# Moving three pieces of side work in a four-layer fp32 attention kernel: an add, GpSimd's leftovers, and the row sums

## The chip, the cores and the metric

The kernel runs on one core of a Trainium2 chip. The metric is the device time in microseconds of one execution. Lower is better. Besides the times there is a profile of one execution, a trace of every instruction on every engine.

## What is computed

The input is x, of shape (4, 64, 64, 128), float32. Four layers follow each other:

```python
x = L0(x)   # two 3x3 convolutions, a gate, causal attention over the 4096 pixels of an image
x = L1(x)   # channel attention (below)
x = L2(x)   # pair block (below)
x = L3(x)   # channel attention again, with its own gamma

def L1(x, gamma):                       # 256 rows of 2048 positions a batch, after a 2x2 regrouping
    energy = einsum("bci,bcj->bij", q, q)
    energy = energy / (d[:, :, None] * d[:, None, :])      # d: the norms of the positions
    attn = softmax(energy, axis=-1)                        # 2048 x 2048 a batch
    return gamma * einsum("bcj,bij->bci", q, attn) + xs

def L2(pair, ...):
    left = pair @ W_left + b_left + pair @ W_eq + b_eq
    right_sum = sum(pair @ W_right + b_right, axis=2)      # over a row of the image
    out = (left * right_sum * sigmoid(pair @ W_gate + b_gate)) @ W_out + b_out
    return layer_norm(out + pair, ln_scale, ln_bias)
```

## The kernel before

The program has two stages. The first is layer 0 (up to about 1240 us in the profile); the change does not touch it. The second runs the eight attention layers, y = 0 to 7, one for each batch of L1 and L3, in the order `LAYERS = [(1, 0), (1, 1), (3, 0), (3, 1), (1, 2), (1, 3), (3, 2), (3, 3)]` (kind, batch). The pair block L2 has no layer of its own: layers 1, 2, 5 and 6 *host* it, each for the batch whose L1 was finished in the layer before, in between their own work. Words below: a *hosting layer* is one of these four.

An attention layer is cut into 32 tiles, t = 0 to 31 (n counts the tiles of all layers): two halves of the queries, 16 tiles of 128 keys each. For a tile, each engine has a fixed program, written out by hand:

- TensorE computes the tile's energies (`energy(n)`, twelve or six 512-column matmuls, or transposes of tiles that are known already by symmetry; some tiles need none), and two tiles later multiplies the exponentials with the values (`apply(n - 2)`, L526 to L528 with tiles `pg,t_planes`, twelve matmuls). fp32 products are made of three matmuls on a high and a low part of each operand.
- ScalarE takes the exponential from PSUM (L1029, or L1017, L1023 to L1033 where parts are copied), and then rounds it into the *high part* Ph (L1039), which waits for `apply(n - 2)`.
- VectorE subtracts, for the *low part* Pl (L1493, `pg<-pexp,pg`). It also transposes blocks in squares (L1293), which SyncE sends on by DMA.
- GpSimd keeps some tiles for later (L1600).

Around this stand *items*, in two lists: `turns_first(n)` before, and `turns_last(n)` behind the apply. They matter here:

- `pt` (tiles 6, 8, 10, 12, 14, 17, 20, 23): four transposes of the batch into PSUM (L778); VectorE subtracts for its low part (L1352). `lg`, one tile later: left and gate matmuls (reading `th`, `tl`); VectorE L1309 and L1313 multiply, GpSimd L1612 makes the low part.
- `oo` (tiles 9, 11, 13, 15, 17, 20, 23, 26, 27): the output matmul of one group, and four transposes (L792) of the output `ot_sb` of the group before, into the second bank. For that group VectorE then runs `layer_norm`: the add of the transposed output onto the batch in SBUF (L1319), statistics (L1322, L1328), and the centring (L1333); GpSimd's `scale_norm` follows with L1617, L1619, L1623 and L1625.
- `z` (tile 28, and tile 2 of the next layer): TensorE broadcasts the softmax scales (L533), VectorE scales the sums (four L1254) and adds one half of the rows onto the batch (two L1258), GpSimd the other half (`add_rows`, two L1606).
- `qt` (tiles 22, 28, 30, 2) and `rd` (tiles 30, 0, 4) prepare the next layer: transposes (L748), VectorE's low part of them (L1213), GpSimd's inverse norms (L1585), a broadcast (L533) and the normalised batch (L1223).
- `ra` (tile 5): the sums over image rows, from partial sums that VectorE reduces in `sum_rows` (L1265).

The energies and items share two pairs of PSUM banks in turn. So each waits, in `pair_free`, until the readers of the item *two before it* in the list are through: for an `oo` these are ScalarE's copy and the add L1319 (`pe.wait_ge(S["z2_ready"], GROUPS * y + i)`), for a `z` the scalings L1254, for a `qt` the second L1213. In the list, the item two before `pt` of tiles 12 and 14, before `lg` of tile 18 and before `z` of tile 28 is an `oo`; two before the energy of tile 29 stands `z`, and two before that of tile 30 the `qt` of tile 28.

At the middle and at the end of a layer the sums in PSUM are copied out (`evacuate`: two copies by ScalarE, two by VectorE, L1302); the apply that begins the next half waits for them.

Of the kernel before, what the change touches and what calls it, by code (L numbers as in the profile page):

```python
# [16 lines left out]
CHUNK = 512  # L17
# [11 lines left out]
GROUPS = 8  # L29
# [80 lines left out]
LAYERS = [(1, 0), (1, 1), (3, 0), (3, 1), (1, 2), (1, 3), (3, 2), (3, 3)]  # L110
NL = len(LAYERS)
# [19 lines left out]
def batch(y):  # L131
    return LAYERS[y][1]


def hosted(y):

    return batch(y - 1) if 1 <= y < NL and LAYERS[y - 1][0] == 1 else None
# [60 lines left out]
def turns_first(n):  # L198

    y, t = divmod(n, PER)  # L200
    items = []
    if 1 <= y < NL:
        items += [("rd", y, 1)] if t == 0 else [("qt", y, 3)] if t == 2 else [("rd", y, 2)] if t == 4 else []
    if y + 1 < NL:
        items += [("rd", y + 1, 0)] if t == 30 else []
    if y < NL and t == 28:
        items.append(("z", y, 0))
    if y < NL and hosted(y) is not None:
        items += [("ra", hosted(y), 0)] if t == 5 else []
        if t - 1 in L2_START:  # L210
            items.append(("lg", hosted(y), L2_START.index(t - 1)))
        if t in L2_START:
            items.append(("pt", hosted(y), L2_START.index(t)))
    return items


def turns_last(n):

    y, t = divmod(n, PER)
    items = []  # L220
    if y >= 1 and t == 2:
        items.append(("z", y - 1, 1))
    if y < NL and hosted(y) is not None:
        items += [("rb", hosted(y), 0)] if t == 5 else []
        if t in OUT_STEP:
            items.append(("oo", hosted(y), OUT_STEP.index(t)))
    if y + 1 < NL and t in QT_STEP:
        items.append(("qt", y + 1, QT_STEP.index(t)))
    return items
# [11 lines left out]
PAIR = {item: 2 * (n % 2) for n, item in enumerate(ORDER)}  # L241
# [3 lines left out]
def build_program(nc, x, W1, b1, W2, b2, Wq, bq, Wk, bk, Wv, bv, W3, b3, gamma1,  # L245
# [3 lines left out]
    with ctx:  # L249
# [3 lines left out]
        def sem(name):  # L253
            return ctx.enter_context(nc.semaphore(name))
# [54 lines left out]
        with ExitStack() as two:  # L309
# [3 lines left out]
            XTb = [sb("xt_a", [P, N]), sb("xt_b", [P, N])]  # L313
# [4 lines left out]
            d2, rd, gz = sb("d2", [P, KT]), sb("rd", [P, KT]), sb("gz", [P, KT])  # L318
# [46 lines left out]
        S = {n: sem(n) for n in names_a + names_b}  # L365
# [794 lines left out]
        def _(dve):  # L1160
# [99 lines left out]
            def sum_rows(y, i):  # L1260

                for q in (2 * i, 2 * i + 1):
                    dve.wait_ge(S["x_pool"], 4 * y + q + 1)
                    dve.wait_ge(S["x_dve"], 4 * y + q + 1)
                    red(xpart[:, q, :], XTb[batch(y) % 2][:, q * 8 * C:(q + 1) * 8 * C].rearrange("p (w k) -> p k w", k=C), AX.X, ALU.add).then_inc(S["xs_ready"], 1)  # L1265
# [29 lines left out]
            def evacuate(h):  # L1295
                dve.wait_ge(S["ap_mm"], KT * (h + 1))
                if h % 2 == 0:
                    dve.wait_ge(mirror_sent[3], TURNED_STEP * (h // 2 + 1))
                if h >= 1:
                    dve.wait_ge(S["x_dve"], 2 * h)  # L1300
                for q in range(2, 4):
                    nc.vector.tensor_copy(stash[:, q], psum[:, 4 + q, :]).then_inc(S["stash_dve"], 1)  # L1302
# [9 lines left out]
                dve.wait_ge(S["sg_ready"], n + 1)  # L1312
                stt(ug[:], sg[:], 1.0, ug[:], ALU.add, ALU.mult).then_inc(S["g_ready"], 1)  # L1313

            def layer_norm(b, f, pair):
                n = GROUPS * b + f
                dve.wait_ge(S["ot_mm"], n + 1)
                z = XTb[b % 2][:, f * CHUNK:(f + 1) * CHUNK]
                tt(z, psum[:, pair + 1, :], z, ALU.add).then_inc(S["z2_ready"], 1)  # L1319
                dve.wait_ge(S["z2_ready"], n + 1)  # L1320
                for h in range(H2G):
                    ins = nc.vector.bn_stats(st[:, f % 2, h, :], z[:, h * C:(h + 1) * C])  # L1322
                ins.then_inc(S["st_ready"], 1)
                dve.wait_ge(S["st_ready"], 2 * n + 1)
                if f >= 2:
                    dve.wait_ge(S["eps_ready"], n - 1)
                for h in range(H2G):
                    ins = nc.vector.bn_aggr(mv[:, f % 2, h, :], st[:, f % 2, h, :])  # L1328
                ins.then_inc(S["st_ready"], 1)
                dve.wait_ge(S["st_ready"], 2 * n + 2)  # L1330
                for h in range(H2G):
                    zh = z[:, h * C:(h + 1) * C]
                    ins = stt(zh, zh, mv[:, f % 2, h, 0:1], ln_s[:], ALU.subtract, ALU.mult)  # L1333
                ins.then_inc(S["centred_ready"], 1)

            def turn(item):
                kind, y, i = item
                pair = PAIR[item]
                if kind == "qt":
                    positions_low(y, 2 * i, pair)  # L1340
                    positions_low(y, 2 * i + 1, pair + 1)
                elif kind == "rd":
                    normalise(y, i, pair)
                elif kind == "z":
                    scale_half(y, i, pair)
                elif kind == "ra":
                    dve.wait_ge(S["ra_mm"], y + 1)
                    nc.vector.tensor_copy(rsum[:], psum[:, pair, 0:H]).then_inc(S["rs_ready"], 1)
                elif kind == "pt":
                    n = GROUPS * y + i  # L1350
                    dve.wait_ge(S["th2_ready"], n + 1)
                    tt(TL[:], psum[:, pair, :], TH[:].bitcast(F32), ALU.subtract).then_inc(S["tl2_ready"], 1)  # L1352
                elif kind == "lg":
                    left_scaled(y, i, pair)
                elif kind == "oo" and i >= 1:
                    layer_norm(y, i - 1, pair)

            elu_min(0)
            elu_min(1)
# [121 lines left out]
            for n in range(NT + 3):  # L1481
                y, t = divmod(n, PER)
                if t == 0 and y >= 1:
                    scale_factors(y - 1, 1)
                if t == 27 and y < NL:
                    scale_factors(y, 0)
                for item in turns_first(n):
                    turn(item)
                if n % KT == 1 and n > 1:
                    evacuate(n // KT - 1)  # L1490
                if n < NT:
                    dve.wait_ge(S["ph_ready"], n + 1)
                    tt(Pl[:, n % 2], pexp[:, n % 2], Ph[:, n % 2].bitcast(F32), ALU.subtract).then_inc(S["pl_ready"], 1)  # L1493
                    turn_squares(n)
                if n == 0:
                    pixels_out(NG - 1)
                for item in turns_last(n):
                    turn(item)
                if t == 30 and y < NL and LAYERS[y][0] == 1:
                    sum_rows(y, 0)  # L1500
                if t == 2 and y < NL and hosted(y) is not None:
                    sum_rows(y - 1, 1)


        @block.gpsimd
        def _(gp):
# [80 lines left out]
            def normalised_low(y, i):  # L1587

                for q in QUARTERS[i]:
                    gp.wait_ge(S["xnh_ready"], 8 * y + 2 * q + 1)  # L1590
                    xs = slice(q * CHUNK, (q + 1) * CHUNK)
                    tt(XNL[:, 0, xs], xn[:, 2 * q % 4], XNH[:, 0, xs].bitcast(F32), ALU.subtract).then_inc(S["xnl_pool"], 1)
# [9 lines left out]
            def add_rows(y, i):  # L1602
                for q in range(2):
                    gp.wait_ge(S["scaled_ready"], 8 * y + 4 * i + 2 * q + 1)
                    xv = xtv(batch(y))[:, 0, (2 * i + q) * CHUNK:(2 * i + q + 1) * CHUNK]
                    tt(xv, stash[:, q], xv, ALU.add).then_inc(S["x_pool"], 1)  # L1606

            def gated_low(b, f):
                n = GROUPS * b + f
                gp.wait_ge(S["gh_ready"], n + 1)  # L1610
                gp.wait_ge(S["o_mm"], n)
                tt(Gl[:], ug[:], Gh[:].bitcast(F32), ALU.subtract).then_inc(S["gl_ready"], 1)  # L1612
# [18 lines left out]
            for n in range(NT + 3):  # L1631
                if n < NT:
                    keep_tiles(n)
                for kind, k, i in turns_first(n) + turns_last(n):
                    if kind == "rd":
                        normalised_low(k, i)
                    elif kind == "z":
                        add_rows(k, i)
                for kind, k, i in turns_first(n - 1) + turns_last(n - 1):
                    if kind == "qt" and i >= 1:  # L1640
                        inverse_norm(k, i - 1)
                    elif kind == "oo" and i >= 1:
                        scale_norm(k, i - 1)
                    elif kind == "lg":
                        gated_low(k, i)


POOL_IDENT = 2
# [41 lines left out]
```

## Time and profile before

| what | value |
|---|---|
| time, median of 3 runs | 2615.92 us (2606.42, 2615.92, 2616.18) |
| the profiled execution | 2606.85 us, of which the trace's span is 2605.1 us |
| TensorE shown busy | 2520.6 us, 97% of the span |
| VectorE, ScalarE, GpSimd busy | 1456.9, 1230.9, 450.4 us |
| TensorE's granted clock | mean 0.993; full level in every slice of the page after the first stage |

A busy TensorE is not TensorE at its peak, since matmuls overlap each other, and the ends shown are modelled. What an engine loses is seen from the starts of its instructions.

### The profile page before, as it was taken

Reading aid. Unit: us, or ns where it says so; the run is one execution under the profiler, and the core shown is the slowest. Engines: PE = TensorE matmul, PEld = TensorE weight load, DVE = VectorE, ACT = ScalarE, POOL = GpSimd, SP = SyncE. Lnnn points to the kernel's source line nnn. Section 1 sums busy time; section 2 is a strip of 40 time slices with the busy share of each in tenths; the row PEclk is TensorE's granted clock in tenths of the full one; section 3 lists DMA queues with packets and bytes.
Section 4 is the critical chain, followed back from the end, with each engine's and each line's share of the span. In section 5 each row is a group of like instructions: output and inputs, shape, how many; then the busy total and the mean of one; then the engine's idle time right before and its main releaser. Section 6 shows DMA issues by size and latency. Waiting matters only on the chain. (4 is left out here: it accounts for less than half of the span.)

```text
span 2605.1 us, 33958 instructions
## 1 busy us (share of the span) xinstructions
PE 2520.6 (97%) x12584; PEld 1803.9 (69%) x12584; DVE 1456.9 (56%) x2307; ACT 1230.9 (47%) x2022; POOL 450.4 (17%) x415
## 2 busy tenths in 40 slices
PE   8999999999999999987999999999999999999998
PEld 6765556655665556543788778778888877777886
DVE  3355534555355634556437677675364667767744
ACT  3233443344333442345465555564655646546554
POOL 3111001100011001001002252351020114414301
PEclk9999999999999999998999999999999999999999
DMA  3000000000000000300221301404325032041141
GB/s 97 21 25 13 25 13 25 25 25 13 25 25 25 13 13 17 81 13 9 41 45 17 62 5 17 66 17 81 49 67 79 1 50 33 1 63 19 43 71 33
DMA packets 428930, 88.71 MB, mean 34 GB/s; under 512 B 343008, under 2 KB 428768, under 8 KB 428768
## 3 DMA queue, kind: packets, MB, share of 16 engines
q1 hardware_dynamic: 428768, 86.55, 16.7%
q8 instruction: 102, 1.67, 0.3%
q14 instruction: 60, 0.49, 0.1%
HBM read 27.78 MB, written 16.78 MB: 17 GB/s over the span
## 5 line engine op out<-in xcount | busy, mean ns | idle before, releaser
L1493 DVE TENSOR_TENSOR pg<-pexp,pg 128x1024 fp32r<-128x1024 f32 x256 | 327.4, 1279 | 440.5 <-ACT pg L1039 440.5
L1207 DVE TENSOR_REDUCE mpart<-psum 128x2 f32<-128x1024 f32 (+1 forms) x288 | 335.9, 1166 | 366.9 <-PE psum L633 290.8
L983 ACT ACTIVATE prob<-psum 128x1024 f32<-128x1024 f32 (+1 forms) x288 | 282.1, 982 | 436.8 <-PE psum L665 305.1
L1039 ACT ACTIVATE pg<-pexp 128x1024 fp32r<-128x1024 f32 x256 | 271.6, 1061 | 314.7 <-PE psum L528 313.6
L526 PE MATMUL psum<-pg,t_planes 128*128 128x512 f32 x1024 | 411.4, 402 | 2.2 <-DVE pg L1493 2.2
L528 PE MATMUL psum<-pg,t_planes 128*128 128x512 f32 x1024 | 405.0, 396 | 0.0
L527 PE MATMUL psum<-pg,t_planes 128*128 128x512 f32 x1024 | 404.7, 395 | 0.0
L526 PE MATMUL psum<-planes,w2h 128*128 128x512 f32 x576 | 261.4, 454 | 0.0
L526 PE MATMUL psum<-xn_planes 128*128 128x512 f32 x640 | 255.2, 399 | 0.4
L527 PE MATMUL psum<-xn_planes 128*128 128x512 f32 x640 | 250.4, 391 | 0.0
L528 PE MATMUL psum<-xn_planes 128*128 128x512 f32 x640 | 249.6, 390 | 0.0
L527 PE MATMUL psum<-planes,w2h 128*128 128x512 f32 x576 | 231.2, 401 | 0.0
L528 PE MATMUL psum<-planes,w2l 128*128 128x512 f32 x576 | 231.1, 401 | 0.0
L1029 ACT ACTIVATE pexp<-psum 128x1024 f32<-128x1024 f32 x128 | 131.3, 1026 | 206.5 <-PE psum L528 206.5
L526 PEld LDWEIGHTS psum<-pg,t_planes 128*128 128x128 f32 x1024 | 192.7, 188 | 47.7 <-issue 6.2
L528 PEld LDWEIGHTS psum<-pg,t_planes 128*128 128x128 f32 x1024 | 192.3, 188 | 46.3
L527 PEld LDWEIGHTS psum<-pg,t_planes 128*128 128x128 f32 x1024 | 192.6, 188 | 41.7
L526 PEld LDWEIGHTS psum<-planes,w2h 128*128 128x128 f32 x576 | 108.7, 189 | 94.2 <-issue 80.7
L633 PE MATMUL psum<-kop,qop 32*128 32x512 f32 (+1 forms) x576 | 141.7, 487 | 29.4 <-DVE mpart L1207 20.0
L691 PE MATMUL psum<-prob,vaug 128*32 128x512 f32 (+1 forms) x1152 | 157.4, 598 | 0.0
L633 PEld LDWEIGHTS psum<-kop,qop 32*128 32x128 f32 x576 | 54.2, 183 | 144.1 <-DVE mpart L1207 72.3
L665 PE MATMUL psum<-qop,kop 32*128 32x512 f32 (+1 forms) x576 | 142.4, 493 | 5.8 <-ACT prob L983 4.9
(231 smaller groups left out, 4090.2 us busy)
## 6 DMA issues: line engine op xcount, KB each, us to landing
kept<-kept SPq DMA_DIRECT2D x496, 64.0 KB, 2.3
kept<-stash SPq DMA_DIRECT2D x144, 64.0 KB, 2.3
xin<-in_x SPq DMA_DIRECT2D x32, 256.0 KB, 3.2
obuf<-in_x SPq DMA_DIRECT2D x32, 256.0 KB, 2.7
after_layer<-obuf SPq DMA_DIRECT2D x32, 256.0 KB, 2.2
xt_a<-after_layer SPq DMA_DIRECT2D x4, 1024.0 KB, 8.4
xt_b<-after_layer SPq DMA_DIRECT2D x4, 1024.0 KB, 10.5
out_x<-xt_a SPq DMA_DIRECT2D x16, 256.0 KB, 3.0
```

Source lines behind the costliest of these rows:

```text
L526: mm(o, wh, xh, start=start, stop=False)
L527: mm(o, wh, xl, start=False, stop=False)
L528: return mm(o, wl, xh, start=False, stop=stop)
L633: last = mm(psum[:, bank + a, 0:width], qop[rows_, g % 3, t * P:(t + 1) * P], kop[rows_, kslot(key), 0:width], start=True, stop=True)
L665: last = mm(psum[:, exp_bank(g, i) + a, w0:], kop[rows_, kslot(key), (t0 + a) * P:(t0 + a + 1) * P], qop[rows_, g % 3, w0:], start=True, s ...
L691: last = mm(psum[q * G32:(q + 1) * G32, bP, w0:], vaug[:, (key % VSLOTS) * TILES + q, :], prob[:, (e + q // 2) % 4, q % 2, w0:], start=n = ...
L983: a(prob[:, e % 4, :, w0:], psum[:, exp_bank(g, i):exp_bank(g, i) + 2, w0:], ACT.Exp).then_inc(S["exp_done"], 1)
L1029: a(pexp[:, n % 2], psum[:, pair:pair + 2, :], ACT.Copy if mirrored[0] else ACT.Exp, accum_out=zsum[:, ih, j:j + 1]).then_inc(S["p_ready"], 1)
L1039: a(Ph[:, n % 2], pexp[:, n % 2], ACT.Copy).then_inc(S["ph_ready"], 1)
L1207: red(mpart[:, 2 * tp:2 * tp + 2, kc], psum[:, bank:bank + 2, 0:width], AX.X, ALU.max).then_inc(S["s_drained"], 1)
L1493: tt(Pl[:, n % 2], pexp[:, n % 2], Ph[:, n % 2].bitcast(F32), ALU.subtract).then_inc(S["pl_ready"], 1)
```

## The change

Three pieces of the second stage change their place in an engine's program; nothing is added or left out.

```diff
@@ vector engine @@
-            def layer_norm(b, f, pair):
-                n = GROUPS * b + f
-                dve.wait_ge(S["ot_mm"], n + 1)
+            def add_output(b, f, pair):
+                dve.wait_ge(S["ot_mm"], GROUPS * b + f + 1)
                 z = XTb[b % 2][:, f * CHUNK:(f + 1) * CHUNK]
                 tt(z, psum[:, pair + 1, :], z, ALU.add).then_inc(S["z2_ready"], 1)
+
+            def layer_norm(b, f):
+                n = GROUPS * b + f
+                z = XTb[b % 2][:, f * CHUNK:(f + 1) * CHUNK]
                 dve.wait_ge(S["z2_ready"], n + 1)
...
                 if n % KT == 1 and n > 1:
                     evacuate(n // KT - 1)
+                for kind, b, f in turns_last(n):
+                    if kind == "oo" and f >= 1:
+                        add_output(b, f - 1, PAIR[kind, b, f])
                 if n < NT:
                     dve.wait_ge(S["ph_ready"], n + 1)
                     tt(Pl[:, n % 2], pexp[:, n % 2], Ph[:, n % 2].bitcast(F32), ALU.subtract).then_inc(S["pl_ready"], 1)
...
-                if t == 30 and y < NL and LAYERS[y][0] == 1:
-                    sum_rows(y, 0)
-                if t == 2 and y < NL and hosted(y) is not None:
-                    sum_rows(y - 1, 1)
+                if t in (0, 2) and y < NL and hosted(y) is not None:
+                    sum_rows(y - 1, t // 2)
@@ gpsimd @@
                 if n < NT:
                     keep_tiles(n)
-                for kind, k, i in turns_first(n) + turns_last(n):
-                    if kind == "rd":
-                        normalised_low(k, i)
-                    elif kind == "z":
-                        add_rows(k, i)
                 for kind, k, i in turns_first(n - 1) + turns_last(n - 1):
                     if kind == "qt" and i >= 1:
                         inverse_norm(k, i - 1)
...
                     elif kind == "lg":
                         gated_low(k, i)
+                for kind, k, i in turns_first(n) + turns_last(n):
+                    if kind == "rd":
+                        normalised_low(k, i)
+                    elif kind == "z":
+                        add_rows(k, i)
```

In the changed kernel L1319 is L1318, L1322 to L1333 are L1325 to L1336, L1352 is L1355, L1493 is L1499, and GpSimd's L1585 to L1625 are L1589 to L1629.

VectorE, tile 11 of a hosting layer, before (`xt_a` is the batch in SBUF):

```order
L1493 TENSOR_TENSOR pg<-pexp,pg 128x1024
L1293 STREAM_TRANSPOSE stash<-pexp 128x512
L1293 STREAM_TRANSPOSE kept<-pexp 128x512
L1319 TENSOR_TENSOR xt_a<-psum,xt_a 128x512
L1322 BN_STATS st<-xt_a 128x6 x4
L1328 BN_AGGR mv<-st 128x2 x4
L1333 SCALAR_TENSOR_TENSOR xt_a<-xt_a,mv,ln_s 128x128 x4
L1352 TENSOR_TENSOR tl<-psum,th 128x512
```

The same place after the change:

```order
L1318 TENSOR_TENSOR xt_a<-psum,xt_a 128x512
L1499 TENSOR_TENSOR pg<-pexp,pg 128x1024
L1293 STREAM_TRANSPOSE stash<-pexp 128x512
L1293 STREAM_TRANSPOSE kept<-pexp 128x512
L1325 BN_STATS st<-xt_a 128x6 x4
L1331 BN_AGGR mv<-st 128x2 x4
L1336 SCALAR_TENSOR_TENSOR xt_a<-xt_a,mv,ln_s 128x128 x4
L1355 TENSOR_TENSOR tl<-psum,th 128x512
```

The add stands in front of the low part; the other seven groups of each hosting layer move alike.

GpSimd, tiles 28 and 29 of a hosting layer, before (`xt_b` is the batch of the layer itself, `xt_a` the hosted one):

```order
L1606 TENSOR_TENSOR xt_b<-stash,xt_b 128x512 x2
L1617 TENSOR_SCALAR rstd<-mv 128x4
L1619 TENSOR_TENSOR rstd<-rstd,half 128x4
L1623 TENSOR_TENSOR xt_a<-xt_a,rstd 128x512
L1625 TENSOR_TENSOR xt_a<-xt_a,ln_b 128x512
L1585 TENSOR_TENSOR rd<-d,half 128x8
```

And after:

```order
L1621 TENSOR_SCALAR rstd<-mv 128x4
L1623 TENSOR_TENSOR rstd<-rstd,half 128x4
L1627 TENSOR_TENSOR xt_a<-xt_a,rstd 128x512
L1629 TENSOR_TENSOR xt_a<-xt_a,ln_b 128x512
L1610 TENSOR_TENSOR xt_b<-stash,xt_b 128x512 x2
L1589 TENSOR_TENSOR rd<-d,half 128x8
```

The last layer norm's scaling is now ahead of the row adds. This is the only place, once in each hosting layer, where GpSimd's order changes.

VectorE at the end of a layer of kind 1 and the start of the next, before, from the last tiles to the copies out of PSUM:

```order
L1213 TENSOR_TENSOR t_planes<-psum,t_planes 128x512 x2
L1265 TENSOR_REDUCE xpart<-xt_b 128x128 x2
L1493 TENSOR_TENSOR pg<-pexp,pg 128x1024
...
L1493 TENSOR_TENSOR pg<-pexp,pg 128x1024
L1293 STREAM_TRANSPOSE kept<-pexp 128x512
L1302 COPY stash<-psum 128x512 x2
```

And after:

```order
L1213 TENSOR_TENSOR t_planes<-psum,t_planes 128x512 x2
L1499 TENSOR_TENSOR pg<-pexp,pg 128x1024
...
L1499 TENSOR_TENSOR pg<-pexp,pg 128x1024
L1293 STREAM_TRANSPOSE kept<-pexp 128x512
L1265 TENSOR_REDUCE xpart<-xt_b 128x128 x2
L1302 COPY stash<-psum 128x512 x2
```

The two reductions move from tile 30 of one layer to tile 0 of the next, in front of the copies; this is so at the ends of layers 0, 1, 4 and 5.

## Rows read from the trace of the kernel before

**Rows 1.** Waits, 1240 us on: line, releaser, total us, times, longest.

```profile
PE psum L778 <- issue: 9.6, 8, 1.8
...
PE psum L526 <- DVE pg L1493: 2.2, 4, 0.6
```

**Rows 2.** Timeline, tile 11 of layer 1: start, length, instruction, [idle before, releaser].

```profile
1465.56 0.60 PE L792 MATMUL psum<-ident,ot_sb 128*128 128x128 f32 x4
...
1466.92 1.23 DVE L1493 TENSOR_TENSOR pg<-pexp,pg 128x1024 fp32r<-128x1024 f32 x1 [2.45 <-ACT pg L1039]
...
1467.62 0.40 PE L527 MATMUL psum<-xn_planes 128*128 128x512 f32 x1
...
1467.85 0.39 PE L528 MATMUL psum<-xn_planes 128*128 128x512 f32 x1
...
1469.28 0.65 DVE L1319 TENSOR_TENSOR xt_a<-psum,xt_a 128x512 f32<-128x512 f32 x1
...
1470.03 0.63 PE L778 MATMUL psum<-ident,xt_a 128*128 128x128 f32 x4 [1.79 <-issue]
```

**Rows 3.** Timeline, tile 12 of layer 1: GpSimd and VectorE.

```profile
1471.34 0.39 POOL L1617 TENSOR_SCALAR rstd<-mv 128x4 f32<-128x4 f32 x1 [1.89 <-DVE mv L1328]
...
1474.04 1.31 POOL L1625 TENSOR_TENSOR xt_a<-xt_a,ln_b 128x512 f32<-128x512 f32 x1
...
1474.64 1.80 DVE L1493 TENSOR_TENSOR pg<-pexp,pg 128x1024 fp32r<-128x1024 f32 x1 [1.62 <-ACT pg L1039]
```

**Rows 4.** Timeline, tile 18 of layer 1: TensorE.

```profile
1502.34 0.47 PE L526 MATMUL psum<-th,sqh 128*128 128x512 f32 x1 [0.16 <-issue]
```

**Rows 5.** Timeline, tile 24 of layer 1: VectorE and GpSimd.

```profile
1534.81 0.69 DVE L1313 SCALAR_TENSOR_TENSOR ug<-sg,ug 128x512 f32<-128x512 f32 x1
1534.84 1.56 POOL L1619 TENSOR_TENSOR rstd<-rstd,half 128x4 f32<-128x4 f32 x1
...
1537.60 1.30 POOL L1625 TENSOR_TENSOR xt_a<-xt_a,ln_b 128x512 f32<-128x512 f32 x1
...
1537.96 2.02 DVE L1493 TENSOR_TENSOR pg<-pexp,pg 128x1024 fp32r<-128x1024 f32 x1 [2.46 <-ACT pg L1039]
...
1538.85 2.27 POOL L1612 TENSOR_TENSOR gl<-ug,gh 128x512 fp32r<-128x512 f32 x1
```

**Rows 6.** Timeline, tiles 28 to 30 of layer 1 (PEld: weight loads).

```profile
1553.14 1.09 PE L533 MATMUL psum<-ident,gz 128*128 128x128 f32 x8 [1.04 <-DVE xt_a L1319]
...
1554.03 0.38 DVE L1328 BATCH_NORM_AGGREGATE mv<-st 128x2 f32<-128x6 f32 x4
...
1555.50 2.48 DVE L1254 TENSOR_TENSOR stash<-stash,psum 128x512 f32<-128x512 f32 x4
...
1556.26 2.59 POOL L1606 TENSOR_TENSOR xt_b<-stash,xt_b 128x512 f32<-128x512 f32 x2 [2.63 <-DVE stash L1254]
...
1557.89 2.11 DVE L1258 TENSOR_TENSOR xt_b<-stash,xt_b 128x512 f32<-128x512 f32 x2
1558.03 0.42 PEld L835 LDWEIGHTS psum<-ident,kept 128*128 128x128 f32 x4 [0.25 <-DVE stash L1254]
...
1559.92 1.22 DVE L1493 TENSOR_TENSOR pg<-pexp,pg 128x1024 fp32r<-128x1024 f32 x1
...
1561.05 1.28 DVE L1213 TENSOR_TENSOR t_planes<-psum,t_planes 128x512 fp32r<-128x512 f32 x2
...
1562.70 0.60 PE L835 MATMUL psum<-ident,kept 128*128 128x128 f32 x4
...
1565.14 1.06 PE L533 MATMUL psum<-ident,rd 128*128 128x128 f32 x8 [0.46 <-POOL rd L1585]
```

**Rows 7.** Timeline, end of layer 1 and start of layer 2.

```profile
1573.29 3.91 DVE L1265 TENSOR_REDUCE xpart<-xt_b 128x128 f32<-128x1024 f32 x2
...
1586.10 1.29 DVE L1302 COPY stash<-psum 128x512 f32<-128x512 f32 x2 [2.04 <-PE psum L528]
...
1589.52 0.48 PE L526 MATMUL psum<-pg,t_planes 128*128 128x512 f32 x1
```

## What was predicted

> **What bounds the kernel now.** I read the page first: the span is 2605.1 us, TensorE is shown busy for 97% of it, and after the convolution stage, which ends near 1240 us, its clock is at the full level to the end. So in the eight attention layers time can only come from gaps on TensorE. I then asked for TensorE's waits from 1240 us on, and read the timeline around each of them. Two things are to be seen there. First, the gaps lie in the four layers that host a batch of the pair block (1, 2, 5 and 6), and each of those layers shows the same gaps at the same tiles, so one is worked out and multiplied by four; its times below are those of layer 1. Second, an idle time as printed is 0.16 us too small: a 512-column matmul is shown 0.39 us long, but the next one starts 0.23 us after it [rows 2].
>
> The gaps of one hosting layer, with that 0.16 us added:
>
> - Tiles 12 and 14, transposes L778: eight waits of 9.6 us in all [rows 1], so 2.4 us a layer plus 0.32, 2.72 us. The page names no releaser. The timeline does: the PSUM pair of L778 is that of the output item two items before, and its reader is the add L1319, which ends at 1469.28 + 0.65 = 1469.93, while L778 starts at 1470.03 [rows 2].
> - Tile 18, first gate matmul: 0.16 + 0.16 = 0.32 us [rows 4], again just after an L1319.
> - Tile 24, an apply that waits for its low part: 2.2 us over four [rows 1], so 0.55 + 0.16 = 0.71 us.
> - Tile 28, broadcasts L533 of the scales, released by L1319: 1.04 + 0.16 = 1.20 us. Just behind it the energy of tile 29 waits 0.25 us for the four scalings L1254 [rows 6].
> - Tile 30, broadcasts L533 of the inverse norms, released by GpSimd: 0.46 + 0.16 = 0.62 us [rows 6].
>
> **The change, part by part.** No instruction is added or taken away; 32 adds, four groups of GpSimd work and four pairs of reductions change places. None of them issues a DMA.
>
> *The add goes in front of the low part.* At tile 11 VectorE idles 2.45 us before the low part L1493, waiting for ScalarE's high part [rows 2]. The transposes L792 that the add reads are done at 1465.56 + 0.60 = 1466.16, so the add runs to about 1466.85, before the low part starts at 1466.92. The new wait therefore holds nothing up: the low part, the block transposes behind it and the DMAs that SyncE sends for those stay where they are. Both the high part and the L792 follow the same apply, so this holds at the other seven tiles within a tenth or two, except tile 23, where the add queues behind another subtraction and makes the low part about 0.3 us late; its reader comes two tiles later. If that cover were gone it would cost 0.3 us a layer. In return TensorE has its PSUM pair three microseconds earlier, at 1466.9 instead of 1469.93. The waits at tiles 12, 14 and 18 go whole: 2.72 + 0.32 = **3.04 us** a layer. What is late next at tile 13 is the subtraction L1352, and it moves up as well, since the layer norm ahead of it is shorter by its add.
>
> *Tile 24.* The low part takes 2.02 us there, from 1537.96, because GpSimd's L1625 is running [rows 5]. GpSimd is late since its L1619, at 1534.84, found VectorE's L1313 (0.69 us, from 1534.81) already running, and took 1.56 us. With the layer norm's add gone from that place GpSimd is at most a tenth earlier: a tie for the order of these two. Won, the gap of 0.71 us goes; lost, it stays. I take the middle, **0.35 us**, and keep 0 and 0.71 for the range.
>
> *Tiles 27 to 30.* The wait of 1.20 us for the add goes. But VectorE has the same work to do before tile 29, and it is earlier only by the add and its hand-over, 0.7 us: the scalings L1254 then end at 1555.50 + 2.48 - 0.7 = 1557.28. So tile 29's energy starts at about 1557.33 instead of 1558.03, and only 0.70 us of 1.20 + 0.25 is kept.
>
> Here GpSimd's new order comes in. Its chain of the last layer norm starts after L1328 (1554.03 + 0.38 - 0.7 = 1553.7) at about 1553.8; from L1617 to the start of L1625 it needs 1474.04 - 1471.34 = 2.70 us, and L1625 takes 1.31 [rows 3], so it holds from 1556.5 to 1557.8. Before, GpSimd was adding rows (L1606) there, beside L1254, and neither slowed the other; the row adds now come after 1557.8, just when VectorE is at its own row adds L1258 and the low part of tile 28. These do slow each other. The low part of tile 12 starts at 1474.64 while L1625 runs to 1475.35, and ends at 1476.44, 1.09 us after that end [rows 3]. The two L1258 start at 1557.89, wait for L1606 to end at 1558.85, and take 1.15 us from there, 0.55 and 0.60 [rows 6]. GpSimd's L1612 at tile 24 ends 1.14 us after the low part that held it (1539.98 to 1541.12) [rows 5]; and the engine that has waited gets in between two instructions of the other. So from 1557.8 they take turns: L1258 to 1558.35, L1606 to 1559.5, L1258 to 1560.05, L1606 to 1561.2, low part to 1562.3, then the two subtractions L1213 (1.28 us) [rows 6] to 1563.5. Tile 30's energy waits for the second of these, since that reads the PSUM pair two items before. It started at 1562.70 [rows 6]; now it starts at 1563.55, **0.85 us later** than before. GpSimd is through at 1561.2. Before, its chain of 2.70 + 1.31 us only began at 1558.85, and ended no sooner than 1562.9; so the inverse norms come at least 1.7 us earlier, and the wait of 0.62 us at tile 30 goes. From tile 28 to 30 the layer loses 0.85 - 0.62 = **0.23 us**. Bounds: if the two engines never meet, VectorE is 0.7 us early at tile 30, a gain of 0.70 + 0.62 = 1.32; if one more L1606 turn falls on VectorE's path, 1.1 us more is lost, and the stretch costs 1.35.
>
> A rule of the Trainium skill bears on these turns: "SBUF — State Buffer", section "Who interferes with whom", says that a VectorE instruction with two inputs in SBUF and a GpSimd instruction that reads SBUF exclude each other, and whichever comes second blocks fully until the first is done. The rows agree with the wait, but a released instruction then ends sooner than its full length would have it: the low part 1.09 us later where 1.23 is its length at tile 11 [rows 2, 3]. If each ran its full length after release, the turns above would be 0.14 us longer for the low part, 0.16 for each L1606 and some 0.1 for each L1258, 0.7 us in all, and the whole sum 2.8 us smaller.
>
> *Row sums in the next layer.* Two reductions of 3.91 us together leave tiles 30 and 31, where they made the low part late for nobody on TensorE, and go to tile 0 of the next layer, in front of the PSUM copies L1302 [rows 7]. VectorE idles 2.04 us there before the copies, so these start 3.91 - 2.04 = 1.87 us later, at 1587.97, and end at 1589.26. Their reader is the apply that starts at 1589.52 [rows 7]. It is hidden, with 0.26 us to spare, and with about half a microsecond more since VectorE comes earlier out of tile 31. I cost it at **nothing**; if the cover goes, each microsecond of overrun costs one, at four places. The reductions' readers come at tile 5. The row adds of GpSimd end 2.4 us later than before (1561.2 against 1558.85): VectorE's reductions wait for them far later, and so do SyncE's stores of layers 2 and 6, in the middle of the program.
>
> **Sum.** 3.04 + 0.35 - 0.23 = 3.16 us a layer, times four, 12.6 us. The profiled execution took 2606.85 us, its span and 1.75 us around it; less 12.6 that is 2594.2. The four executions shown lie two at 2606 to 2607 and two at 2616, and nothing in the change touches the stage in which TensorE's clock fell; from the median of 2615.92 the sum gives 2603.3. I cannot tell at which level the next median falls, and give the middle, **2599 us**.
>
> **The rivals.**
> - *The engines do not meet at tile 28.* For it: L1254 and L1606 ran side by side unhindered. Against: L1258 and every low part beside a GpSimd pass is lengthened. Then a layer gains 3.04 + 0.35 + 1.32 = 4.71, in all 18.8 us: 2588 or 2597.
> - *They meet harder, or full lengths count, and tile 24 is lost.* 3.04 - 1.35 = 1.69 to 3.04 - 0.93 = 2.11 a layer, 7 to 8.5 us: 2598 to 2609.
> - *The change doesn't do what it says:* L778 waits for something else, as its row names no releaser. Against it, L1319's end stands 0.10 us before L778's start. Then 2.72 x 4 of the sum is missing, 1.7 us are left: 2605 or 2614.
> - *Slower: the reductions hold the copies.* If they took twice their 3.91 us in the new place, the copies would end 3.7 us after the apply was due, and four layers would lose 0.5 us more each than they gain: about 2609 or 2618. From 3.4 us of extra time (0.26 + 3.16) it decides. Against: nothing on GpSimd reads SBUF there for long.
>
> **How the numbers follow.** Main case 0.50, engines do not meet 0.20, meet harder 0.18, no effect 0.06, slower 0.06. The range reaches from the first rival's low to the harder meeting's usual end: **2588 to 2607 us**. A measurement of this kernel can tell about 0.5%, 13 us, from no change. The main case is just at it: at one level of both medians, somewhat under half of it and the first rival pass, 0.42; with the new median on the lower level and the old on the upper nearly all do. Together: faster 0.54, within 0.5% 0.40, slower 0.06.
>
> **What would show it.** L1319's successor starts right after L792 and the low part's start does not move; L778 at tiles 12 and 14 follows its energy at 0.23 us; L533 at tile 28 loses its wait for the add; on VectorE L1258, the low part of tile 28 and L1213 stretch over 6.3 us, GpSimd's L1606 is longer than 1.31 us, and tile 30's energy waits about 1.6 us for L1213; L533 at tile 30 waits for nothing; the apply behind L1302 starts without a gap. The forecast is wrong if L1606 and L1258 keep their lengths, if L1213 ends before TensorE is there, or if L778 still waits.

## The result, and the profile after

| kernel | median us (runs) | lowest to highest | ratio to before, 95% interval |
|---|---|---|---|
| before | 2612.63 (6) | 2606.42 to 2616.18 | |
| after | 2601.77 (6) | 2597.51 to 2603.96 | 0.9953 [0.9939, 0.9968] |

The changed kernel is 0.47% faster, 10.9 us by the medians: a real gain, just under the 0.5% that I had called the least that can be told. The forecast was 2599 us.

The profiled executions tell less by their spans, 2605.1 and 2600.3 us, because TensorE's clock fell for longer in the first stage of the second one. The mean over windows of the two traces (stretch, length, TensorE busy, granted clock as a share of full, DMA) shows it, before and then after:

```profile
1180.00:1262.00 82.00, 69.97 (x402) 0.87 0.04 11
```

```profile
1180.00:1262.00 82.00, 68.49 (x374) 0.77 0.03 10
```

So I measure the second stage by itself, from the start of the first low part to the start of the last; both stand in the line of that instruction (shortest, median and longest in ns, first and last start in us), before and after:

```profile
L1493 DVE TENSOR_TENSOR pg<-pexp,pg x256: 1204/1226/2124, 1246.6 to 2589.6; 128x1024 fp32r<-128x1024 f32 x128
```

```profile
L1499 DVE TENSOR_TENSOR pg<-pexp,pg x256: 1201/1226/2332, 1255.4 to 2584.7; 128x1024 fp32r<-128x1024 f32 x128
```

The stage took 1343.0 us before and 1329.3 after: **13.7 us** less, where the sum said 12.6. This measure does not feel the first stage, and all experiments are compared by it.

TensorE's waits after the change, in the second stage (line, releaser, total us, times, longest):

```profile
PE psum L835 <- DVE t_planes L1213: 5.6, 4, 1.4
PE psum L835 <- DVE stash L1254: 2.2, 4, 0.6
PE psum L792 <- DVE t_planes L1213: 1.0, 4, 0.3
PE psum L526 <- DVE pg L1499: 0.6, 1, 0.6
```

The eight waits of L778 [rows 1] are gone, and so are those of L533 at tiles 28 and 30 [rows 6] and the one at tile 18 [rows 4]. Tile 30's energy, L835, waits for the subtractions L1213, 1.39 us as printed; tile 29's still waits for L1254. At tile 24 one wait of four is left.

The place of rows 2 after, from tile 11 of layer 1 to the transposes L778 of tile 12, in the timeline (start, length, engine, instruction):

```profile
1474.99 0.69 DVE L1318 TENSOR_TENSOR xt_a<-psum,xt_a 128x512 f32<-128x512 f32 x1 [1.74 <-PE psum L792]
...
1475.71 1.22 DVE L1499 TENSOR_TENSOR pg<-pexp,pg 128x1024 fp32r<-128x1024 f32 x1
...
1476.64 0.39 PE L528 MATMUL psum<-xn_planes 128*128 128x512 f32 x1
...
1476.87 0.60 PE L778 MATMUL psum<-ident,xt_a 128*128 128x128 f32 x4
```

The add follows the transposes L792 at once, in what used to be VectorE's idle time, and L778 follows the last matmul of the energy after 0.23 us, without a gap.

The end of layer 1 after, tiles 28 to 30, VectorE first and then GpSimd. The rows that begin at 1563.24 and 1564.44 are the second ones of the pairs in the rows ahead of them:

```profile
1559.80 2.47 DVE L1254 TENSOR_TENSOR stash<-stash,psum 128x512 f32<-128x512 f32 x4
1562.19 2.86 DVE L1258 TENSOR_TENSOR xt_b<-stash,xt_b 128x512 f32<-128x512 f32 x2
1563.24 1.80 DVE L1258 TENSOR_TENSOR xt_b<-stash,xt_b 128x512 f32<-128x512 f32 x1
1564.97 2.33 DVE L1499 TENSOR_TENSOR pg<-pexp,pg 128x1024 fp32r<-128x1024 f32 x1
1567.22 1.28 DVE L1213 TENSOR_TENSOR t_planes<-psum,t_planes 128x512 fp32r<-128x512 f32 x2
...
1561.50 1.27 POOL L1629 TENSOR_TENSOR xt_a<-xt_a,ln_b 128x512 f32<-128x512 f32 x1
1562.72 3.49 POOL L1610 TENSOR_TENSOR xt_b<-stash,xt_b 128x512 f32<-128x512 f32 x2
1564.44 1.78 POOL L1610 TENSOR_TENSOR xt_b<-stash,xt_b 128x512 f32<-128x512 f32 x1
1566.18 2.63 POOL L1589 TENSOR_TENSOR rd<-d,half 128x8 f32<-128x8 f32 x1
```

And what TensorE does there:

```profile
1562.33 0.66 PE L835 MATMUL psum<-ident,kept 128*128 128x128 f32 x4 [0.55 <-DVE stash L1254]
...
1568.56 0.66 PE L835 MATMUL psum<-ident,kept 128*128 128x128 f32 x4 [1.39 <-DVE t_planes L1213]
...
1570.43 0.82 PE L533 MATMUL psum<-ident,rd 128*128 128x128 f32 x6
```

Each instruction of the one engine ends 0.5 to 1.5 us after the one of the other that was in its way. L1258 and the low part, 2.11 and 1.22 us long before [rows 6], take 2.86 and 2.33.

### The profile page after: what moved, and what is told of

Same layout as the page of the kernel before. It is cut to its first block and busy times, and to the rows that moved or that the text cites. A ratio compares the mean times of both kernels' runs of the same rounds, so it can differ in the third digit from the quotient of the medians.

```text
span 2600.3 us, 33954 instructions
## 1 busy us (share of the span) xinstructions
PE 2526.4 (97%) x12580; PEld 1810.2 (70%) x12584; DVE 1456.2 (56%) x2307; ACT 1230.2 (47%) x2022; POOL 454.2 (17%) x415
## 5 line engine op out<-in xcount | busy, mean ns | idle before, releaser
L1499 DVE TENSOR_TENSOR pg<-pexp,pg 128x1024 fp32r<-128x1024 f32 x256 | 326.6, 1276 | 398.7 <-ACT pg L1039 397.5
L526 PE MATMUL psum<-pg,t_planes 128*128 128x512 f32 x1024 | 411.3, 402 | 0.6 <-DVE pg L1499 0.6
L526 PE MATMUL psum<-planes,w2h 128*128 128x512 f32 x576 | 261.7, 454 | 0.0
L526 PE MATMUL psum<-xn_planes 128*128 128x512 f32 x640 | 255.2, 399 | 0.4
L1029 ACT ACTIVATE pexp<-psum 128x1024 f32<-128x1024 f32 x128 | 131.3, 1026 | 206.7 <-PE psum L528 206.7
L526 PEld LDWEIGHTS psum<-pg,t_planes 128*128 128x128 f32 x1024 | 192.7, 188 | 45.9 <-issue 4.5
L526 PEld LDWEIGHTS psum<-planes,w2h 128*128 128x128 f32 x576 | 108.8, 189 | 94.4 <-issue 80.8
```

The source lines that it names most:

```text
L526: mm(o, wh, xh, start=start, stop=False)
L1029: a(pexp[:, n % 2], psum[:, pair:pair + 2, :], ACT.Copy if mirrored[0] else ACT.Exp, accum_out=zsum[:, ih, j:j + 1]).then_inc(S["p_ready"], 1)
```

## The experiments

**GpSimd's old order.** The changed kernel, but in GpSimd's program the two loops stand as before:

```diff
                     keep_tiles(n)
+                for kind, k, i in turns_first(n) + turns_last(n):
+                    ... (rd: normalised_low, z: add_rows)
                 for kind, k, i in turns_first(n - 1) + turns_last(n - 1):
...
-                for kind, k, i in turns_first(n) + turns_last(n):
-                    ... (rd: normalised_low, z: add_rows)
```

> The changed kernel with GpSimd's order put back (row adds ahead of the last layer norm's scaling); add and row sums stay moved. Measure: the time from the first low part to the last, 1343.0 us before, 1329.3 in the changed kernel. Theory (GpSimd's new order makes its row adds meet VectorE's, and so makes tile 30's energy wait 1.55 us in each hosting layer): L1606 begins beside the scalings again, the second L1213 ends some 0.3 us before TensorE arrives, the 1.55 us go, and up to 0.6 us come back at tile 30 where the inverse norms are later: 1323 to 1325.5 us. Rival (VectorE's queue at tile 28 is simply full, in whatever order GpSimd works): the wait at tile 30 stays above 1.2 us, 1328 to 1330 us. Tile 24's tie can add or take 1.5 us in either.

Measured: 2595.47 us, median of 4 runs, ratio 0.9935 [0.9918, 0.9952]; second stage 1325.4 us, 3.9 us less than the changed kernel's. Its waits at the end of a layer:

```profile
PE psum L835 <- DVE stash L1254: 2.2, 4, 0.6
PE psum L533 <- POOL rd L1589: 1.7, 4, 0.4
```

Tile 30's energy no longer waits, and the broadcast of the inverse norms does so again. In the timeline of layer 1, VectorE and then GpSimd:

```profile
1555.34 2.09 DVE L1258 TENSOR_TENSOR xt_b<-stash,xt_b 128x512 f32<-128x512 f32 x2
1557.36 1.21 DVE L1499 TENSOR_TENSOR pg<-pexp,pg 128x1024 fp32r<-128x1024 f32 x1
1558.49 1.28 DVE L1213 TENSOR_TENSOR t_planes<-psum,t_planes 128x512 fp32r<-128x512 f32 x2
...
1553.71 2.56 POOL L1610 TENSOR_TENSOR xt_b<-stash,xt_b 128x512 f32<-128x512 f32 x2 [1.90 <-DVE stash L1254]
```

L1610 lies beside L1254, and neither is lengthened. L1258 still waits once for the end of L1610, 2.09 us long and about as before, but the turns behind it are gone: 1.55 us of wait a layer are saved and 0.60 given back. The new order of GpSimd is the part of the change that costs.

**GpSimd's new order alone.** The kernel before, with only these two loops exchanged:

```diff
-                for kind, k, i in turns_first(n) + turns_last(n):
-                    ... (rd: normalised_low, z: add_rows)
                 for kind, k, i in turns_first(n - 1) + turns_last(n - 1):
...
+                for kind, k, i in turns_first(n) + turns_last(n):
+                    ... (rd: normalised_low, z: add_rows)
```

> The kernel before with only GpSimd's order changed. Theory: the turns between the row adds appear here too, about 0.7 us later than in the changed kernel; tile 30's energy waits about 1.5 us, the wait of 0.62 us for the inverse norms goes, and the time from the first low part to the last grows from 1343.0 to about 1346.7 us. Rival (the new order helps, and only together with the early add is it late): the wait of 0.62 goes and nothing else, 1340.5 us.

Measured: 2622.41 us in one run; second stage 1347.7, 4.7 us more than before. Tile 30's wait for L1213 is there in all four layers, and the one for the inverse norms isn't:

```profile
PE psum L835 <- DVE t_planes L1213: 5.6, 4, 1.4
PE psum L533 <- DVE xt_a L1319: 2.5, 2, 1.2
```

So the loss does not come from the add's new place. The wait of L533 for L1319 (the second row shows two of the layers, the other two have the same on `xt_b`) is 1.40 us in each layer, where it was 1.20 [rows 6]; 1.55 + 0.20 - 0.62 is 1.13 a layer, 4.5 in all. The 0.20 was not in the sum that I expected, 3.7 us.

**The add alone.** The kernel before, with `layer_norm` split as in the change and `add_output` in front of the low part, and GpSimd and the row sums as they were:

```diff
+                for kind, b, f in turns_last(n):
+                    if kind == "oo" and f >= 1:
+                        add_output(b, f - 1, PAIR[kind, b, f])
                 if n < NT:
                     dve.wait_ge(S["ph_ready"], n + 1)
```

> The kernel before with only the add in front of the low part; GpSimd's order and the row sums as before. Theory (the row sums cost and bring nothing in either place): from the first low part to the last within 0.5 us of the run with GpSimd's old order, 1323 to 1325.5 us. Rival (the row sums in tiles 30 and 31 hold something up that the move frees): 1 us or more longer than that run.

Measured: 2599.24 us in one run; second stage 1325.4 us, the same as the changed kernel with GpSimd's old order, which differs from this one by the row sums alone. The whole gain comes from the add, 17.6 us; moving the row sums changes nothing.

**The last layer norm behind tile 28's items.** With GpSimd's old order, tile 29 still waits for the scalings L1254 and tile 30 for the inverse norms. If what makes these late is the last layer norm ahead of them, the waits go when it comes later. This kernel has the add, the row sums, GpSimd's old order and:

```diff
@@ vector engine @@
-                elif kind == "oo" and i >= 1:
+                elif kind == "oo" and 1 <= i < GROUPS:
                     layer_norm(y, i - 1)
...
+                if t == 28 and y < NL and hosted(y) is not None:
+                    layer_norm(hosted(y), GROUPS - 1)
@@ gpsimd @@
-                    elif kind == "oo" and i >= 1:
+                    elif kind == "oo" and 1 <= i < GROUPS:
                         scale_norm(k, i - 1)
...
+                if n % PER == 29 and n < NT and hosted(n // PER) is not None:
+                    scale_norm(hosted(n // PER), GROUPS - 1)
```

> GpSimd's old order as in the first run, and the last layer norm of a hosting layer (statistics and centring on VectorE, scaling on GpSimd) goes behind the items of tile 28: on VectorE behind the two L1213, on GpSimd behind the inverse norms. Theory (what is late at tiles 29 and 30 is VectorE's queue ahead of the scalings and of L1213, and nobody needs that norm before tile 2 of the next layer): the wait of 0.76 us at tile 29 and the one at tile 30 go, 4 x 2.3 us, 1320 us from the first low part to the last; against the kernel before 0.9% less in time. Rival (the norm, now beside tile 29's low part and the normalised batch, makes those late and the gap comes back at tiles 30 and 31): 1323 us or more.

Measured: 2589.82 us, median of 6 runs, ratio 0.9918 [0.9904, 0.9933]; second stage 1319.7. What is left of TensorE's waits:

```profile
PE psum L792 <- DVE t_planes L1213: 1.1, 4, 0.3
PE psum L526 <- DVE pg L1499: 0.6, 1, 0.6
```

Layer 1, VectorE:

```profile
1552.99 2.48 DVE L1254 TENSOR_TENSOR stash<-stash,psum 128x512 f32<-128x512 f32 x4 [0.21 <-PE psum L533]
1555.38 2.23 DVE L1258 TENSOR_TENSOR xt_b<-stash,xt_b 128x512 f32<-128x512 f32 x2
1557.54 1.21 DVE L1499 TENSOR_TENSOR pg<-pexp,pg 128x1024 fp32r<-128x1024 f32 x1
```

L1254 now starts right behind its broadcast, and the waits at tile 29 and for the inverse norms are gone. It is faster than the kernel before and than the changed one.

**The reductions twice.** This tests the cover that I gave the row sums, the idle time that hides them. The changed kernel, with each reduction of tile 0 done once more, over the same result (more work, same output):

```diff
+                    if i == 0:
+                        again[0] += 1
+                        red(xpart[:, q, :], ...).then_inc(S["again"], 1)
+                        dve.wait_ge(S["again"], again[0])
                     red(xpart[:, q, :], ...)
```

> The changed kernel, with each of the two reductions L1265 that now stand in front of the copies L1302 (tile 0 of layers 1, 2, 5 and 6) done twice in a row, the second time over the same result. If the reductions were hidden only by the cover I gave them (1.87 us late, some 0.8 us to spare before the apply behind the copies): 3.9 us more start the copies at about 1592.6 + 3.9 = 1596.5 in layer 2, they end 1.3 us later, the apply waits about 3 us at four places, and the stretch from the first to the last low part grows from 1329.3 by about 12 us to 1341. Rival, that this apply has other slack or that the copies are not what it waits for: no wait there, 1329.3. Half way (a wait of 1 to 2 us) would mean that the cover was larger than I read it. In no case are the gains at tiles 12, 14 and 18 touched.

Measured: 2612.17 us in one run; second stage 1346.4 us, 17.1 more than the changed kernel and 5 more than expected (L1302 is L1308 in this kernel):

```profile
PE psum L526 <- DVE stash L1308: 12.1, 4, 3.2
```

The apply waits for the copies at four places: from start to start 3.48 us more in layer 1 and 3.19 in each of the others, 13.0 in all. The copies start 3.99 us later behind the first reduction than in the changed kernel, so the cover was 0.80 us in three layers (0.51 in layer 1); I had read 0.26 and half a microsecond. The rest is TensorE's clock. The windows behind these waits in layers 1, 2, 5 and 6:

```profile
1409.00:1414.00 5.00, 4.54 (x15) 0.68 0.00 0
1596.00:1601.00 5.00, 5.00 (x12) 0.50 0.00 0
2091.00:2096.00 5.00, 4.84 (x25) 1.00 0.01 3
2276.00:2281.00 5.00, 4.80 (x25) 1.00 0.02 3
```

In layer 2 the matmuls follow each other after 0.43 us and not 0.23:

```profile
1595.97 0.77 PE L526 MATMUL psum<-pg,t_planes 128*128 128x512 f32 x1 [2.94 <-DVE stash L1308]
1596.53 0.63 PE L527 MATMUL psum<-pg,t_planes 128*128 128x512 f32 x1
1596.96 0.63 PE L528 MATMUL psum<-pg,t_planes 128*128 128x512 f32 x1
```

Counted from the first matmul behind the wait, the next transposes (L748 in layer 2, L778 in layer 1) come 2.6 us later in layer 2 than in the changed kernel, and 1.4 us later in layer 1. With the waits that is 17.0 of the 17.1. The cover is confirmed in three layers of four; that each microsecond of overrun costs one, as I had written, is not.

**Tile 24's tie.** The changed kernel, with the addition of epsilon done twice for the group whose scaling falls on tile 24, so that GpSimd's L1623 starts 0.3 us later there (more work, same output):

```diff
+                if f == 5:
+                    again[0] += 1
+                    ts(rstd[:, f % 2], mv[:, f % 2, :, 1], EPS_L, None, ALU.add).then_inc(S["again"], 1)
+                    gp.wait_ge(S["again"], again[0])
```

> The changed kernel with one tiny instruction more on GpSimd: for the group whose scaling falls on tile 24, the addition of epsilon to the four variances (L1621, 0.23 us) is done twice, so that L1623 starts about 0.3 us later there. Theory, that a tie of L1313 and L1623 decides whether the low part of tile 24 meets GpSimd's last pass: L1623 now starts about 1540.7 against 1540.45 of L1313 in layer 1, finds it running and takes 1.3 us or more in all four layers; the low part of tile 24 takes about 2 us in each; the apply waits 0.72 us four times and not once, and the stretch from the first to the last low part grows from 1329.3 by 3 x 0.72 = 2.2 us to 1331.5. Rival, that the apply had slack there of its own and the one wait in layer 6 came from something else: one wait or none, 1329.3.

Measured: second stage 1331.2 us, 1.9 more than the changed kernel. In this kernel L1623 is L1629. Layer 1:

```profile
1531.16 0.69 DVE L1313 SCALAR_TENSOR_TENSOR ug<-sg,ug 128x512 f32<-128x512 f32 x1 [0.52 <-ACT sg L1073]
1534.31 2.02 DVE L1499 TENSOR_TENSOR pg<-pexp,pg 128x1024 fp32r<-128x1024 f32 x1 [2.46 <-ACT pg L1039]
...
1531.41 1.34 POOL L1629 TENSOR_TENSOR rstd<-rstd,half 128x4 f32<-128x4 f32 x1
```

```profile
PE psum L526 <- DVE pg L1499: 2.6, 4, 0.9
```

All four layers wait again, three of them some 0.55 us as in the kernel before. In layer 6, where the order was lost in the changed kernel too (below), the second addition meets L1313 itself, and the wait grows to 0.88 us. The one execution took 2594.75 us, less than the changed kernel's median although its second stage is longer: its mean clock was 0.993, that of the changed kernel's profiled execution 0.987. A single total does not resolve two microseconds here; the stage does.

**GpSimd's copy behind the scaling.** The faster kernel from above, and at tile 24 the copy L1604 behind the scaling:

```diff
-                if n < NT:
+                if n < NT and n % PER != 24:
                     keep_tiles(n)
...
+                if n < NT and n % PER == 24:
+                    keep_tiles(n)
```

> The kernel with the last layer norm behind tile 28's items, and in it GpSimd's copy L1604 of tile 24 behind the scaling of the layer norm and not in front of it. GpSimd then needs only the statistics, which are there at about 1538.0 of the changed kernel's times, 1.9 us before the copy's data; its last pass L1631 ends about 1.5 us before the low part of tile 24 starts, and the copy lies between them. Theory: that low part takes its 1.22 us in all four layers, the one wait of 0.6 + 0.16 us at tile 24 is gone, and only the waits of 0.27 + 0.16 us at tile 23 are left: 1319.7 - 0.7 = 1319.0. Rival, that the passes now meet the centring L1336 and L1309 on VectorE and make these late: the sigmoid's product L1313 comes later, the left and gate items wait, 1320 or more. Against the kernel before 0.992, as without this edit.

Measured: 2592.52 us, median of 4 runs, ratio 0.9917 [0.9897, 0.9938]; second stage 1318.3 us. Only one kind of wait is left, `L792 <- L1213` at tile 23, 1.1 us as printed over four. GpSimd's last pass of tile 24 and its copy are now ahead of the low part, which takes its 1.22 us. GpSimd's copy and then VectorE (L1604 is L1606 here):

```profile
1544.02 0.63 POOL L1606 COPY kept<-pexp 128x512 f32<-128x512 f32 x1
...
1545.20 1.22 DVE L1499 TENSOR_TENSOR pg<-pexp,pg 128x1024 fp32r<-128x1024 f32 x1 [2.27 <-ACT pg L1039]
```

By the ratios it and the one without this edit can't be told apart; by the stage it is 1.4 us better. By the starts of the low parts, 0.8 of that comes from layer 6, where the wait was, and 0.2 from each of the other three. There the low part of tile 24 still met GpSimd's last pass and took 1.44 us without this edit, and the apply behind it came 0.14 us late, too little to be listed as a wait.

## Why the prediction was right, and which step was off

By its steps, in microseconds a layer. Measured is how much earlier than before the low parts start, each start counted from the first low part of its trace: between tiles 11 and 21, between 24 and 26, and from there to tile 8 of the next layer.

| step | predicted | measured |
|---|---|---|
| waits at tiles 12, 14 and 18 | 3.04 gained | 3.20 gained, all waits gone |
| tile 24 | 0.35 gained | 0.60 in layers 1, 2 and 5, 0 in layer 6 |
| tiles 28 to 30 | 0.23 lost | 0.17 to 0.30 lost, 0.22 on the mean |
| row sums | nothing | nothing |
| four layers | 12.6 | 13.7 |

The mechanism held at each step but one, tile 24 in layer 6, and two terms were too small: the waits at tiles 12, 14 and 18 by 0.6 us in all, and tile 24 by 0.4.

**The add.** It holds the low part up by nothing at tile 11 and by 0.25 us at tile 23, where I had put 0.3, and L778 follows its energy. The rival that L778 waits for something else is gone. The waits were worth 3.20 us and not 3.04, since a wait costs a little more than the idle time and the 0.16 us that I had added: at tile 24 before, L526 starts at 1540.12 after its wait, and the next matmul 0.32 us later instead of 0.23.

**Tile 24** is the step that I read wrongly. I called it a tie, took the middle, 0.35 us, and multiplied by four; it was won in three layers and never open in the fourth, 0.45 on the mean. In layer 1, GpSimd and VectorE after the change:

```profile
1540.39 1.04 POOL L1623 TENSOR_TENSOR rstd<-rstd,half 128x4 f32<-128x4 f32 x1
...
1540.45 0.69 DVE L1313 SCALAR_TENSOR_TENSOR ug<-sg,ug 128x512 f32<-128x512 f32 x1 [0.59 <-ACT sg L1073]
1543.60 1.43 DVE L1499 TENSOR_TENSOR pg<-pexp,pg 128x1024 fp32r<-128x1024 f32 x1 [2.46 <-ACT pg L1039]
```

In layer 6:

```profile
2393.54 0.69 DVE L1313 SCALAR_TENSOR_TENSOR ug<-sg,ug 128x512 f32<-128x512 f32 x1 [0.52 <-ACT sg L1073]
2396.69 2.02 DVE L1499 TENSOR_TENSOR pg<-pexp,pg 128x1024 fp32r<-128x1024 f32 x1 [2.46 <-ACT pg L1039]
...
2393.78 1.34 POOL L1623 TENSOR_TENSOR rstd<-rstd,half 128x4 f32<-128x4 f32 x1
```

In layer 6 before the change:

```profile
2398.61 0.69 DVE L1313 SCALAR_TENSOR_TENSOR ug<-sg,ug 128x512 f32<-128x512 f32 x1
...
2398.85 1.35 POOL L1619 TENSOR_TENSOR rstd<-rstd,half 128x4 f32<-128x4 f32 x1
```

Before, L1619 started 0.03 us behind L1313 in layer 1 [rows 5] and 0.02 in layers 2 and 5; now it is 0.06 ahead. In layer 6 it was 0.24 behind before and still is. So layer 6 was no tie, and the trace of the kernel before showed it; the error was to work out one layer for all four.

The traces also show where the difference comes from. L1313 waits for ScalarE's sigmoid (L1073), GpSimd for the exponential (L1029), which ScalarE computes just ahead of it. In layers 1, 2 and 5 the sigmoid waits for TensorE and starts 0.3 us after the end of the exponential, in layer 6 it starts at that end, so that L1313 comes sooner there. Why TensorE is ahead in layer 6 stays open. What the add's move gave GpSimd is its copy L1600, 0.68 to 0.69 us long in layers 1, 2 and 5 while the centring L1333 was still running on VectorE, and 0.61 now; in layer 6 the centring had ended and the copy took 0.61 already.

A lead of sixty nanoseconds is worth 0.60 us here. Even then the low part meets GpSimd's last pass, 1.43 us against 1.22; with GpSimd's copy behind the scaling it no longer does, and tile 24 gives 0.80 us in layers 1, 2 and 5 and 0.77 in layer 6. The run with 0.3 us more on GpSimd lost the tie in all four layers, so the mechanism is shown.

**Tiles 28 to 30.** Tile 29's wait was to be 0.75 us, and is 0.55 + 0.16 as printed, 0.76 from start to start. From the end of L1254 to tile 30's L835 I had worked out 1563.55 - 1557.28 = 6.27 us; it is 1568.56 - 1562.27 = 6.29. The wait of 1.60 us was forecast, and is 1.55. The rivals "never meet" and "meet harder" are both gone. One thing I had not written down: the inverse norms meet the low part too, and L1589 takes 2.63 us where it takes 1.64 with GpSimd's old order. TensorE reads them 1.6 us later, so this costs nothing here.

The order of the turns agrees with a rule of the Trainium skill ("SBUF — State Buffer", section "Who interferes with whom"): a VectorE instruction with both inputs in SBUF and a GpSimd instruction that reads SBUF exclude each other. The blocking agrees with the trace. Once released, an instruction ends sooner than after its full length: L1610 ends at 1566.22 and the low part at 1567.30, 1.08 us later and not 1.22. The same section says that a VectorE instruction on two tensors does not contend with GpSimd when at most one of them is in SBUF. The trace agrees: L1254, with one input in PSUM, keeps its 2.47 us beside GpSimd's passes.

**The row sums** are hidden. The copies end at 1593.83 and the apply starts at 1594.79 without a gap; the run with the reductions twice gives a cover of 0.80 us, about what I had read, but 0.51 in layer 1.

**The total.** I expected 12.6 us and gave 2599, the middle between two levels of the time before. Before came to 2612.63 over six runs, after to 2601.77; 10.9 us is less than the 13.7 of the stage; the first stage moves a total by more than these 2.8 us from run to run, as the first low part starts at 1246.6 us in the one profile and at 1255.4 in the other. That the total came so near is in part luck: the six runs before do not lie at two levels but spread from 2606 to 2616.

## What to carry to other kernels

Move an instruction that frees a PSUM bank into idle time in front of a longer one, where its own input is there already; here that was worth 17.6 us. Before changing the order on GpSimd, list which VectorE instructions each of its passes will then run beside: here it was free beside L1254, which reads PSUM, and took turns with those that have both inputs in SBUF. Where one stretch of a trace is to stand for four, look at the other three as well: tile 24 was a tie in three layers only. Where another stage's clock moves the total, measure the stage that was changed.

## What the runs showed that I had not expected

A wait of 3.2 to 3.5 us on TensorE in an otherwise full stage can cost more than itself: at two of four such places the clock then stood at the lower of its levels, 1.2 GHz, for some microseconds, which cost 1.4 and 2.6 us (layers 1 and 2); at the other two (layers 5 and 6) it did not fall, though the waits of layers 2, 5 and 6 were equally long. What tells them apart I can't say from these runs. The waits of up to 1.8 us in the kernel before [rows 1] showed no such fall.
